# Layer norms with the mean taken out of the weights, and a last batch scanned in two token halves, in a Mamba block with a mixture-of-experts layer

**Profile.** How to read it: one execution, slowest core, us unless ns; L and a number is a source line. 1 busy time by engine, 2 the same in 40 slices (tenths; PEclk the granted TensorE clock), 3 DMA queues, 4 the chain that set the end, 5 groups by cost and what they waited for, 6 DMA issues and landing times. The chain is left out here.

```text
span 641.0 us, 10666 instructions
## 1 busy us (share of the span) xinstructions
PE 578.5 (90%) x3570; PEld 463.0 (72%) x3570; DVE 581.5 (91%) x1087; ACT 516.8 (81%) x765; POOL 561.4 (88%) x393
## 2 busy tenths in 40 slices
PE   7694777899998999999999999999999988899896
PEld 5263664677776886787777786888678777788795
DVE  4799999999999999999999999999999999985543
ACT  4684788698998999889988999889989887874552
POOL 1499979899899999999999999999999999975444
PEclk9799898799999999999999999999999989999899
DMA  8691740345005810284025700392006700100000
GB/s 227 252 373 66 304 157 17 136 196 198 1 18 161 336 67 2 86 311 182 2 84 179 301 17 2 120 359 100 2 0 236 327 1 2 33 2 1 18 2 16
DMA packets 28438, 78.41 MB, mean 122 GB/s; under 512 B 4160, under 2 KB 19680, under 8 KB 20192
## 3 DMA queue, kind: packets, MB, share of 16 engines
q1 hardware_dynamic: 28384, 77.74, 32.8%
HBM read 75.11 MB, written 2.62 MB: 121 GB/s over the span
## 5 line engine op out<-in xcount | busy, mean ns | idle before, releaser
L401 POOL TENSOR_TENSOR hb<-u,b_all 128x1024 f32<-128x1024 f32 x128 | 304.7, 2388 | 15.8 <-PE y_ps L1171 8.8
L844 DVE TENSOR_TENSOR_SCAN s_ps<-s_ps,hb 128x512 f32<-128x512 f32 x184 | 221.5, 1218 | 6.3 <-ACT s_ps L572 3.5
L572 ACT ACTIVATE s_ps<-dt,a_neg 128x512 f32<-128x512 f32 x256 | 169.1, 685 | 33.7 <-DVE hb L851 23.4
L506 ACT ACT_TABLE_LOAD x136 | 174.5, 1283 | 3.1 <-PEq L1449 0.7
L1171 PE MATMUL y_ps<-ident,hb 128*128 128x128 f32 x1024 | 145.0, 277 | 10.5 <-DVE hb L851 8.1
L1171 PEld LDWEIGHTS y_ps<-ident,hb 128*128 128x128 f32 x1024 | 121.1, 143 | 32.0 <-DVE hb L851 10.8
L415 POOL TENSOR_TENSOR act<-act,w_feat 128x512 f32<-128x512 f32 (+1 forms) x99 | 114.7, 1161 | 21.8 <-DVE act L923 16.5
L851 DVE TENSOR_TENSOR hb<-s_ps,c_all 128x512 f32<-128x512 f32 x184 | 122.5, 677 | 1.0 <-DVE s_ps L844 0.5
L625 ACT ACTIVATE silu_g<-g_ps 128x512 f32<-128x512 f32 (+3 forms) x126 | 69.1, 549 | 53.8 <-PE g_ps L1216 51.1
L923 DVE TENSOR_TENSOR act<-silu_g,u_ps 128x512 f32<-128x512 f32 (+3 forms) x126 | 77.9, 618 | 23.3 <-PE u_ps L1216 16.4
L408 POOL TENSOR_TENSOR hb<-hb,c_all 128x512 f32<-128x512 f32 x72 | 92.2, 1283 | 0.7 <-DVE hb L844 0.7
(11 more groups left out here) (165 smaller groups left out, 820.4 us busy)
## 6 DMA issues: line engine op xcount, KB each, us to landing
b_all<-bc_dram SPq DMA_DIRECT2D x32, 1024.0 KB, 7.7
c_all<-bc_dram SPq DMA_DIRECT2D x32, 1024.0 KB, 5.8
xln<-in_L_attn_x_dram SPq DMA_DIRECT2D x8, 256.0 KB, 2.8
x<-in_L_attn_x_dram SPq DMA_DIRECT2D x8, 256.0 KB, 2.8
out_dram<-y_out SPq DMA_DIRECT2D x7, 256.0 KB, 5.7
c_all<-in_L_ffn_wg_dram SPq DMA_DIRECT2D x1, 704.0 KB, 6.4
c_all<-in_L_ffn_wu_dram SPq DMA_DIRECT2D x1, 704.0 KB, 4.7
w_down<-in_L_ffn_wd_dram SPq DMA_DIRECT2D x1, 704.0 KB, 13.4
```

The lines of the kernel that those rows point to most:

```text
L401: G.tensor_tensor(hb[:, n % SLOTS:n % SLOTS + 2], u[:, h].unsqueeze(1).broadcast_to([P, 2, L]), b_all[:, s:s + 2], ALU.mult).then_inc(bu_r ...
L506: A.preload_act_table_set(name)
L572: A.activation(s_ps[:, n % BANKS], dt[:, h], ACT.Exp, scale=a_neg[:, h, s:s + 1]).then_inc(dA_ready, 1)
L844: V.tensor_tensor_scan(h_of, s_ps[:, n % BANKS], hb[:, n % SLOTS], 0.0, ALU.mult, ALU.add).then_inc(scan_done, 1)
```

**Starting point.**

| | us |
|---|---|
| median of three runs | 643.0 |
| the profiled execution | 642.78 |
| its span in the profile | 641.0 |
| PE busy | 578.5 |
| VectorE (DVE) busy | 581.5 |
| ScalarE (ACT) busy | 516.8, of it 174.5 in 136 table loads |
| GpSimd (POOL) busy | 561.4 |

**Reference program.**

```python
def _layernorm(x, axis=-1, eps=1e-05):
    m = jnp.mean(x, axis=axis, keepdims=True)
    v = jnp.var(x, axis=axis, keepdims=True)
    return (x - m) / jnp.sqrt(v + eps)

# selective scan, for each token, channel and state
dA = jnp.exp(dt_i[..., None] * A)
h = dA * h + dt_i[..., None] * B_i[:, None, :] * x_i[..., None]
y = jnp.einsum('bds,bs->bd', h, C_i)
...
y = y + xc * D
y = y * jax.nn.silu(z)
return y @ W_out
...
eo = jnp.einsum('eti,eih->eth', jax.nn.silu(hg) * hu, wd)
y = jnp.einsum('te,eth->th', wdense, eo)
shared = jax.nn.silu(xf @ swg) * (xf @ swu) @ swd
return (y + shared).reshape(B, S, H)
...
x = x + _layernorm(_L0_attn_ref(_layernorm(x, axis=-1), ...), axis=-1)
x = x + _layernorm(_L0_ffn_ref(_layernorm(x, axis=-1), ...), axis=-1)
```

**Modification.**

- The 16 weight blocks of the output and down projections are centred once in the opening, on ScalarE: one activation sums each row, and a second one subtracts the row's mean. The outputs of these products then have the mean zero, and their layer norms need only a sum of squares.
- The statistics of those norms, and of the norm ahead of the experts, are taken on ScalarE with Square activations that accumulate. The last of these takes its mean from the norm at the start of the layer, since what is added to it has the mean zero. GpSimd makes variance plus epsilon, and the power. The scaling by ScalarE (`normalize_o`, `normalize_f`) is gone: VectorE scales and adds in one instruction per 128 tokens.
- Batch 7 is scanned in two token halves. A unit is then two states of 256 tokens, with two decays, two scans and, in the first half, one reduction that carries the last states over.
- GpSimd has eight units to multiply by C instead of nine.
- The lists of all engines are put in a new order, and the late weights are loaded ahead of the second batch's input.

```diff
-    POOL_UNITS = (1, 5, 9, 13, 17, 21, 23, 25, 29)
+    POOL_UNITS = (1, 5, 9, 13, 17, 21, 25, 29)
...
+        def unit(b, k):
+            return (k // NS, k % NS, 0) if b < NB - 1 else (k // 8 % 2, 2 * (k % 8), k // 16)
...
             def opening():
-                load_xres(0); load_x(1); load_xres(1); store_bc(0); load_b(0, 0); load_c(0, 0); load_b(0, 1)
...
+                late_weights(); load_x(1); load_xres(0); store_bc(0); load_b(0, 0); load_c(0, 0); load_b(0, 1)
...
             def scales_o(i):
-                scales(i, blocks(i), rsO, nmO, varO_ready, powO_done, rsO_ready)
+                at = blocks(i)
+                pool.wait_ge(ssO_ready, i + 1)
+                if i:
+                    pool.wait_ge(x1_ready, i)
+                G.tensor_scalar(rsO[:, at], ssO[:, at], 1.0 / DM, EPS, ALU.mult, ALU.add).then_inc(varO_ready, 1)
+                pool.wait_ge(varO_ready, i + 1)
+                G.tensor_tensor(rsO[:, at], rsO[:, at], neg_half[:, at], ALU.pow).then_inc(rsO_ready, 1)
...
-                A.activation(s_ps[:, n % BANKS], dt[:, h], ACT.Exp, scale=a_neg[:, h, s:s + 1]).then_inc(dA_ready, 1)
+                if b < NB - 1:
+                    A.activation(s_ps[:, n % BANKS], dt[:, h], ACT.Exp, scale=a_neg[:, h, s:s + 1]).then_inc(dA_ready, 1)
+                else:
+                    for j in range(2):
+                        last = A.activation(states(s_ps[:, n % BANKS])[:, j], dt[:, h, half_tokens(t)], ACT.Exp,
+                                            scale=a_neg[:, h, s + j:s + j + 1])
+                    last.then_inc(dA_ready, 1)
...
+            def sum_squares(blocks_of, of, squares, ss, done, mean=None):
+                for q in blocks_of:
+                    bias = {} if mean is None else dict(bias=mean[:, q:q + 1])
+                    last = A.activation(squares[:, q], of[:, q], ACT.Square, accum_out=ss[:, q:q + 1], **bias)
+                last.then_inc(done, 1)
+
+            def stats_o(i):
+                acte.wait_ge(o_ps, i + 1)
+                if i:
+                    acte.wait_ge(varO_ready, i)
+                sum_squares(each_block(i), by_block(in_bank("o", i)), sqO, ssO, ssO_ready)
...
+            def sum_weights(c):
+                rows, w = centred[c]
+                if c == 0:
+                    acte.wait_ge(zeros_ready, 3)
+                    acte.wait_ge(early_loaded, 16 * EARLY)
+                elif c == NH:
+                    acte.wait_ge(late_loaded, 16 * LATE)
+                A.activation(w, w, ACT.Identity, accum_out=w_sum[0:rows, c:c + 1]).then_inc(w_summed, 1)
+
+            def mean_weights():
+                acte.wait_ge(w_summed, NH + TILES)
+                A.activation(w_mean[:], w_sum[:], ACT.Copy, scale=-1.0 / DM).then_inc(w_mean_ready, 1)
+
+            def centre_weights(c):
+                rows, w = centred[c]
+                if c == 0:
+                    acte.wait_ge(w_mean_ready, 1)
+                A.activation(w, w, ACT.Identity, bias=w_mean[0:rows, c:c + 1]).then_inc(w_centred, 1)
...
-            def normalize_f(i):
-                acte.wait_ge(rsG_ready, i + 1)
-                f = by_block(in_bank("f", i))
-                normalize(each_block(i), f, f, rsG, nmG, fn_ready)
-
             def opening():
-                normalize_x(0); take_xnT(0); decay_rates(); silu_conv(0, 0); silu_conv(0, 1); silu_z(0, 0)
...
+                normalize_x(0); take_xnT(0); sum_weights(0); decay_rates(); silu_conv(0, 0); silu_conv(0, 1)
+                sum_weights(1); sum_weights(2); sum_weights(3); take_xproj(0); sum_weights(4); silu_z(0, 0)
...
-            def stats_o(i):
-                dve.wait_ge(o_ps, i + 1)
-                stats(steps_before(i), blocks(i), by_block(in_bank("o", i)), stO, mvO, rsO, nmO, lnO_step, varO_ready)
...
+                for j in range(2):
+                    last = V.tensor_tensor_scan(states(h_of)[:, j], states(s_ps[:, n % BANKS])[:, j], states(hb[:, n % SLOTS])[:, j],
+                                                carry[:, h, s + j:s + j + 1] if t else 0.0, ALU.mult, ALU.add)
+                last.then_inc(scan_done, 1)
+                if t == 0:
+                    dve.wait_ge(scan_done, n + 1)
+                    V.tensor_reduce(carry[:, h, s:s + 2], states(h_of)[:, :, L // 2 - 1:L // 2], AX.X, ALU.add).then_inc(carried, 1)
...
-                V.tensor_tensor(x1[:, b % 2, at], by_block(in_bank("o", i))[:, at], x1[:, b % 2, at], ALU.add).then_inc(x1_ready, 1)
+                for q in each_block(i):
+                    last = V.scalar_tensor_tensor(x1[:, b % 2, q], o[:, q], rsO[:, q:q + 1], x1[:, b % 2, q], ALU.mult, ALU.add)
+                last.then_inc(x1_ready, 1)
...
             def closing():
...
+                gate_tile(6, 13); up_tile(6, 13); down(6, 11); start_y(8, 1); down(6, 12); transpose_x1(7)
+                down(6, 13); sum_unit(7, 24); logits(7); sum_unit(7, 26); gate_tile(7, 0); up_tile(7, 0)
+                sum_unit(7, 25); gate_tile(7, 1); sum_unit(7, 27); up_tile(7, 1); gate_tile(7, 2)
+                sum_unit(7, 28); sum_unit(7, 29); sum_unit(7, 30); down(7, 0); up_tile(7, 2); sum_unit(7, 31)
```

More of the change, by code:

```diff
@@ L157, in home @@
         def home(stage, i, h=None):
-            if i == NB:
+            if i == NB and (stage, h) != ("yT", 0):
                 return second_half[stage]
@@ new lines, in scales_o @@
+                pool.wait_ge(ssO_ready, i + 1)
[4 more added lines that the diff above has]
+                G.tensor_tensor(rsO[:, at], rsO[:, at], neg_half[:, at], ALU.pow).then_inc(rsO_ready, 1)
+            def scales_x1(i):
+                at = blocks(i)
+                pool.wait_ge(ss2_ready, i + 1)
+                if i:
+                    pool.wait_ge(x1n_ready, i)
+                G.tensor_scalar(rs2[:, at], ss2[:, at], 1.0 / DM, EPS, ALU.mult, ALU.add).then_inc(var2_ready, 1)
+                pool.wait_ge(var2_ready, i + 1)
+                G.tensor_tensor(rs2[:, at], rs2[:, at], neg_half[:, at], ALU.pow).then_inc(pow2_done, 1)
+                pool.wait_ge(pow2_done, i + 1)
+                G.tensor_tensor(nm2[:, at], neg_mean[:, batch(i), at], rs2[:, at], ALU.mult).then_inc(rs2_ready, 1)
@@ L388, in make_u @@
+            def scales_f(i):
+                at = blocks(i)
+                pool.wait_ge(ssG_ready, i + 1)
+                if i:
+                    pool.wait_ge(y_ready, i)
+                G.tensor_scalar(rsG[:, at], ssG[:, at], 1.0 / DM, EPS, ALU.mult, ALU.add).then_inc(varG_ready, 1)
+                pool.wait_ge(varG_ready, i + 1)
+                G.tensor_tensor(rsG[:, at], rsG[:, at], neg_half[:, at], ALU.pow).then_inc(rsG_ready, 1)
             def make_u(b, h):
@@ new lines, in stats_o, with stats_x1, stats_f @@
+            def stats_o(i):
+                acte.wait_ge(o_ps, i + 1)
+                if i:
+                    acte.wait_ge(varO_ready, i)
+                sum_squares(each_block(i), by_block(in_bank("o", i)), sqO, ssO, ssO_ready)
+            def stats_x1(i):
+                acte.wait_ge(x1_ready, i + 1)
+                if i:
+                    acte.wait_ge(var2_ready, i)
+                sum_squares(each_block(i), x1[:, batch(i) % 2], sq2, ss2, ss2_ready, neg_mean[:, batch(i)])
+            def stats_f(i):
+                acte.wait_ge(down_done, TILES * (i + 1))
+                if i:
+                    acte.wait_ge(varG_ready, i)
+                sum_squares(each_block(i), by_block(in_bank("f", i)), sqG, ssG, ssG_ready)
@@ new lines, in _ @@
+            centred = [(P, w_out[:, h]) for h in range(NH)] + [(n, s_down[0:n, j]) for j, n in enumerate(SHARED)] + \
+                [(P, w_down[:, j]) for j in range(ROUTED)]
+            def sum_weights(c):
[6 more added lines that the diff above has]
+                A.activation(w, w, ACT.Identity, accum_out=w_sum[0:rows, c:c + 1]).then_inc(w_summed, 1)
@@ L672, in iteration @@
                 silu_tile(cur, 10)
-                normalize_o(nxt)
+                discount(ahead, 7)
+                discount(ahead, 8)
+                take_xnT(far)
                 discount(ahead, 9)
-                take_xnT(far)
+                stats_x1(nxt)
                 discount(ahead, 10)
@@ L690, in iteration @@
                 discount(ahead, 18)
+                normalize_x1(nxt)
+                discount(ahead, 19)
+                take_xproj(far)
                 take_x1T(nxt)
-                take_xproj(far)
-                discount(ahead, 19)
                 discount(ahead, 20)
                 discount(ahead, 21)
+                discount(ahead, 22)
                 router_exp(nxt)
                 silu_tile(nxt, 0)
+                stats_f(cur)
                 silu_tile(nxt, 1)
-                normalize_f(cur)
+                take_w_feat(nxt)
                 silu_tile(nxt, 2)
-                step_size(far, 0)
-                discount(ahead, 22)
-                take_w_feat(nxt)
+                silu_tile(nxt, 3)
                 discount(ahead, 23)
```

(138 more changed lines are left out.)

732 lines of the change are left out of this document (356 added, 376 removed).

**Estimate beforehand.** The prediction took GpSimd to set the steady period, with TensorE capping what the closing can pack. It summed 643 - 7 (steady stage) - 11 (closing) + 2 (opening) = 627 us, between 616 and 638.

**Effect.** New time over old: 1.0079, so slower.

The changed kernel takes 646.9 us, the median of five runs (644.51 to 648.47), against 642.95 us for the kernel before in the same comparison. The two medians differ by 0.6%, 4 us. The ratio estimated from all runs of the comparison is 1.0079, with a 95% interval of 1.006 to 1.0098: slower by 0.8%. The profiled execution took 646.9 us, with a span of 645.1.

The account below looks back on a forecast made before the run.

Parts of the forecast that it names:

- the join of the halves with the feed-forward tiles: Closing: the second half's scans run under batch 6's feed-forward tiles and fill idle time, a gain of 11 us.
- a gain of 7 us in the steady stage: Steady stage: GpSimd sets the new period and loses about 1 us per batch, 7 us over seven batches.
- a loss of 2 us in the opening: Opening: 32 ScalarE activations, some 15 us mostly in idle time, and a wait for late weights cost 2 us.
- the engine that would set the steady period: Steady stage: GpSimd, relieved of about 1 us per batch, sets the period, not the 30 us VectorE alone would suggest.
- a gain of 4 to 5 us per batch: Steady stage: VectorE gives up 6.4 us of statistics, takes on about 1.6 us, of a period of roughly 72.
- the scaled adds and the added product: Steady stage: VectorE's new work, a product with C and finer scaled adds, about 1.6 us together per batch.
- The strongest way to the other side: Steady stage and end: ScalarE's added Squares (2 to 4 us per batch) and doubled decays set the pace, about 648 us.
- A slower time: Whole kernel: slower than before by over 0.2%, chance 0.09.

**Why the prediction was wrong.**

The main cause: the change is 0.8% slower because batch 7's scans and decays are cut into twice as many instructions of half the length, and because nothing else that it does gains more than about 1 us. With one decay of 512 columns and one scan per unit in batch 7, no carry between the halves, and every list as in the changed kernel, the time is 641.6 us, a ratio to the kernel before of 1.0001 (0.9978 to 1.0024) where the changed kernel has 1.0079 (1.006 to 1.0098). The difference of 0.78% is 5 us. The forecast was 627 us, between 616 and 638; the time is 646.9.

In the traces the sum comes out. At the first scan of batch 7 the changed kernel is 0.5 us later than the kernel before, less than the 1.5 us by which two executions of the same instructions up to there differ. From there to the end it takes 140.3 us, 135.6 with undivided instructions, and 136.7 before: the join of the halves with the feed-forward tiles gives 1.1 us, and the doubled instructions take 4.7. So the span of 641.0 us becomes 641.0 + 0.5 - 1.1 + 4.7 = 645.1. The forecast had a gain of 7 us in the steady stage, 11 us for the join, nothing for the doubled instructions, and a loss of 2 us in the opening.

The doubled instructions were not priced. Of the halves the forecast counted only the gain. The changed kernel's 62 decays of 256 columns between 504 and 645 us keep ScalarE busy for 26.2 us, and the 31 of 512 columns of the kernel before took 20.5. The 64 scans of 256 columns keep VectorE busy for 42.4 us where 32 of 512 took 38.8, and the carries add some 2.5 us. Until the last scan ends, VectorE is busy for 77.0 us with the doubled instructions and for 71.0 without them, and that part of the closing takes 88.6 and 83.6 us. So most of the price is likely VectorE's; scans, carries and decays were not doubled one by one. Half a decay costs 466 ns here, more than half of 685. The Trainium skill ("Perfetto Trace Analysis", section "Optimizing Scalar/DVE Operations") names an overhead per instruction on these two engines and says that larger operations can improve throughput where the engine is saturated; this trace agrees, with 2 x 466 - 685 = 247 ns more per unit for the decays.

The join of the halves with the feed-forward tiles was forecast to give 11 us. The mechanism is there, and the time is given back ahead of it. TensorE's stall from 592 to 608 us went away, 16.0 us busy of 16 instead of 13.3, and from the end of the last scan to the end it takes 51.8 us instead of 62.6, which is the 11 us of the forecast. But the last scan itself starts at 592.6 us instead of 577.1, and the first feed-forward product of batch 6 at 564.6 instead of 548.5. TensorE was busy for 60.4 of the 75 us from 505 to 580 where it was 66.7. Its granted clock there was 0.95 on the mean instead of 0.98: 6.8 us at 1.2 GHz, in two stretches, instead of 3.4, and 2.4 GHz otherwise. Idle time at the end was filled with work taken from a stretch that then had more idle time itself. Even with undivided instructions batch 7's scans take 83.6 us instead of 74.1, and the closing, from the first scan of batch 7, 638.9 - 503.3 = 135.6 us against 136.7 before: the join is worth about 1 us, not 11.

GpSimd was named as the engine that would set the steady period, with 1 us to gain per batch. That step failed. GpSimd's busy time did fall, from 69.2 to 68.4 us per batch, but the period went from 70.5 to 70.4 us, and with 2 us less of GpSimd's work per batch the time did not move (ratio 1.0074, inside the changed kernel's interval). GpSimd was chosen because it was busy for 94.6 of 96 us. In the old order it is busy for nearly the whole time, but hardly anything waits for it: of the waits over 150 ns between 363 and 504 us only two of TensorE, 1.0 us in all, are for GpSimd.

The steady stage gained nothing from VectorE either, which was said to keep a gain of 4 to 5 us per batch. Taking another 1.8 us of busy time per batch from VectorE moved the period by 0.2 us and the time by 3.5 us (ratio 1.0025); 1.8 us per batch from TensorE left the period at 70.4 us, and the ratio of 1.0061 is not clear of the changed kernel's. So none of the three busiest engines alone sets the period. What does set it stays open: my reading is that the engines pass the waits to one another through three decay banks, one gate bank and one up bank, so that what one gives up the next takes, but no run changed the banks or relieved ScalarE. Following the waits back through the traces does not decide it. In the kernel before VectorE has the largest part, between 43 and 64 of 70.4 us per batch; in the changed kernel it has between 14 and 48 us, depending on how an instruction is treated that was released while its engine was still busy. The Trainium skill ("Perfetto Trace Analysis", section "Identifying the Most-Contended Engine") advises to work first on the engine with the highest occupancy; by that rule VectorE, busy for 95.0 of 96 us, was the right one, and the measurement decides: some 13 us less of its work in seven batches gave 3.5 us.

VectorE's gain was also mis-sized. The durations of small instructions overlap in the trace, so a sum of durations says too much: per batch VectorE's durations add up to 3.5 us less than before (78.6 to 75.1), but its busy time fell by 1.1 us only (69.4 to 68.3), and not by 4 to 5. By their durations the scaled adds and the added product cost 2.1 us where 1.6 was taken, with four adds of 342 ns each for one of 675 ns. And in the new order a product by C stands right behind the scan whose result it reads ten or eleven times per batch, where the old order has one such pair. In the steady batches such a product ends 737 ns after its scan, and one that reads an earlier scan's result 582 ns: some 1.5 us per batch for the ten pairs. A run bears this out: with the new norms in the old order, and so without the ten pairs and with one product fewer on VectorE (0.7 us), its busy time was 66.4 us per batch, 3.0 us less than before.

The order of the lists was taken as given in the forecast. With the new norms in the old order the kernel took 657.2 us (1.0251), 10 us more than the changed kernel, with a period of 72.7 us: there GpSimd waits for ScalarE's sums, 8.5 us in three batches. That tells one placing of the new steps in the old lists and no more; whether the new norms could gain in a better order stays open. Two kernels with closings joined from both lists, the halves behind the old iterations (675.6 us) and batch 7 whole behind the new ones (646.6 us), have stalls of their own, of 25.6 us and 6.3 us of TensorE behind VectorE's products, and do not tell the halves from their list.

The opening was forecast at 2 us. Without the centring activations the ratio is 1.0061 (1.0039 to 1.0082) instead of 1.0079: 1 us, which the intervals don't separate from none.

The strongest way to the other side, that ScalarE becomes the engine that sets the pace and holds up the decays, with 648 us, came nearest. Its number was right within 1.1 us, and the doubled decays are part of the change that costs the time. But its mechanism is not what the traces show, so the number was in part luck: the steady period did not rise, ScalarE is busy for 87.0 of 96 us where it was 87.5, and between 505 and 560 us VectorE waits for no decay over 150 ns. A slower time had been given a chance of 0.09. What misled was to take an engine's free time in one stretch as time that can be had, without asking what the same lists must then do earlier.

**What to carry to other kernels.**

Where three engines are busy for 96 to 99% and hand work to one another through two or three buffers, a lighter engine can give little: a busy share of 98% does not mean that anything waits for that engine, and a relief of each engine in turn, under the same lists, tells more than the share or one way of following the waits. Price a cut into halves as twice the number of instructions at their measured duration for the smaller shape, on every engine that has them, and set it against what the overlap can give once the stretch that lends the work is counted too. In kernels with fixed lists compare changes under the same lists; one variant here with lists joined from two kernels was 33 us slower than the kernel before.

**What the runs showed that was not expected.**

An accumulating Square of 128 columns is followed by a reading of the accumulator of 188 to 214 ns, where the Square itself takes 282 ns from PSUM; both overlap with their neighbours. ScalarE's durations add up to 2.1 us more per batch (67.5 to 69.6), and its busy time in the steady 96 us still did not rise (87.45 to 86.98); it has lost eight scaling activations of about 430 ns per batch, and two table loads in the whole run (134 in all, 136 before, of 1283 ns each).

A scan of 256 columns with an initial value from a tile takes 739 ns, and one with a constant 681 ns.

A product on VectorE that reads the result of the scan right before it ends 737 ns after that scan, and one that reads an older result 582 ns after it.

The relief of an engine that is busy for 93.7 of 96 us by 2 us per batch did not move the period: the engine only waited 2 us longer.
